# A second layer-norm route through ScalarE sums and roots, with four engines' shares of the normalising moved

## The diff under test

The row sum of x plus output is no longer taken from x. The scaling of the output product accumulates the sum of what it writes (`row_sum`), and the mean of the part that x held before comes from the statistics taken ahead of Mamba plus the mean of the constant; GpSimd adds these up (`neg_base`, `negative_means`). All squares run on ScalarE, and roots as exp(-0.5 ln(v)), for two groups at a time. GpSimd normalises groups 0 and 1 as (x + neg_mean) * rstd, ScalarE group 2, VectorE group 3 without a shift. The row-id product goes from ScalarE to VectorE in the second stage; groups are stored in the order 0, 1, 3, 2. Declarations, and a slice for `log_var`, are left out below.

```diff
 ACT_BT_AT, PE_U_AT, ACT_U_AT = 10, 12, 15
 Y_BANK = (0, 1, 0, 6)
-ACT_GROUPS = (2, 3)
+PAIR = 2
 ROUTER_BANK = 7
...
             return slice(g * GC, (g + 1) * GC)
         def wait_normalised(engine, s, g):
-            if s == 2 and g == GROUPS - 1:
-                engine.wait_ge(last_normal, 1)
+            if s == 2:
+                engine.wait_ge(new_normal[g], 1)
             else:
...
                 rows = xn_dram[l].rearrange("(p c) d -> p c d", p=P)
                 y_rows = y_dram[l].rearrange("(p k c) d -> p k c d", k=TOPK, p=P)
-                for g in range(GROUPS):
+                for g in (0, 1, 3, 2) if l else range(GROUPS):
                     wait_normalised(sp, 2 * l, g)
...
                 pool.wait_ge(yvar_ready, g + 1)
                 pool.tensor_tensor(yrstd[:, v], var_y[:, v], neg_half[:, v], ALU.pow).then_inc(yrstd_ready, 1)
-            def negative_mean(i):
-                v = grp(ACT_GROUPS[i])
-                pool.wait_ge(sums_ready, i + 1)
-                pool.tensor_tensor(neg_mean[:, v], row_sum[:, v], mean_part[:, v], ALU.mult).then_inc(means_ready, 1)
-            def root_of_squares(i):
-                v = grp(ACT_GROUPS[i])
-                pool.wait_ge(squares_ready, i + 1)
-                pool.wait_ge(means_ready, i + 1)
-                chain(pool.tensor_scalar(row_var[:, v], row_square[:, v], 1.0 / D, EPS, ALU.mult, ALU.add))
-                pool.tensor_tensor(rstd[:, v], row_var[:, v], neg_half[:, v], ALU.pow).then_inc(rstd_ready, 1)
+            def base_means():
+                pool.wait_ge(var_ready, 2 * GROUPS)
+                pool.wait_ge(constant_ready, 1)
+                chain(pool.tensor_tensor(neg_base[:], mv[:, :, 0], neg_one[:], ALU.mult))
+                chain(pool.tensor_tensor(neg_base[:], neg_base[:], constant_mean[:].to_broadcast([P, C]), ALU.add))
+            def negative_means(g):
+                v = slice(g * GC, (g + PAIR) * GC)
+                chain(pool.tensor_tensor(neg_mean[:, v], row_sum[:, v], mean_part[:, v], ALU.mult))
+                pool.tensor_tensor(neg_mean[:, v], neg_mean[:, v], neg_base[:, v], ALU.add).then_inc(means_ready, PAIR)
+            def normalise(g):
+                pool.wait_ge(means_ready, g + 1)
+                pool.wait_ge(rstd_ready, 2 * GROUPS + g + 1)
+                for c in range(g * GC, (g + 1) * GC):
+                    i = pool.tensor_scalar(xn[:, c, :], x[:, c, :], neg_mean[:, c:c + 1], rstd[:, c:c + 1], ALU.add, ALU.mult)
+                i.then_inc(new_normal[g], 1)
             def add_output(q):
...
                     pool.tensor_tensor(rows, rows, spread(out_c[:], 1, [P, GC, D]), ALU.add).then_inc(cb_added, 1)
+                base_means()
                 def add_delta(q):
...
             for g in range(GROUPS):
                 rsqrt_y(g)
-            for g in range(GROUPS):
-                add_output(g)
-            for i in range(len(ACT_GROUPS)):
-                negative_mean(i)
-            for g in range(GROUPS):
-                if g in ACT_GROUPS:
-                    root_of_squares(g - ACT_GROUPS[0])
-                else:
-                    rsqrt(2, g)
-                mean_shift(2, g)
+            for g in range(0, GROUPS, PAIR):
+                for q in range(g, g + PAIR):
+                    add_output(q)
+                negative_means(g)
+            for g in range(PAIR):
+                normalise(g)
+            pool.wait_ge(means_ready, GROUPS)
+            mean_shift(2, 2)
             ffn(1)
...
             def normalise(s, g):
-                act.wait_ge(shift_ready, (GROUPS if s else 0) + g + 1)
-                if s:
-                    act.wait_ge(xn_stored[g], 16)
+                act.wait_ge(shift_ready, GROUPS + 1 if s else g + 1)
                 for c in range(g * GC, (g + 1) * GC):
                     i = nc.scalar.activation(xn[:, c, :], x[:, c, :], ACT.Identity, bias=shift[:, c:c + 1],
                                              scale=rstd[:, c:c + 1])
-                i.then_inc(xn_ready, 1)
+                i.then_inc(new_normal[g] if s else xn_ready, 1)
             def scale_output(q):
...
                 act.wait_ge(out_done, q + 1)
                 for c in range(GC):
+                    at = q * GC + c
                     i = nc.scalar.activation(out_scaled[:, q, c * P:(c + 1) * P], ps[:, 2 + q, c * P:(c + 1) * P],
-                                             ACT.Copy, scale=yrstd[:, q * GC + c:q * GC + c + 1])
+                                             ACT.Identity, scale=yrstd[:, at:at + 1], accum_out=row_sum[:, at:at + 1])
                 i.then_inc(out_scaled_s, 1)
-            def row_sums(i):
-                g = ACT_GROUPS[i]
+            def row_squares(g):
+                act.wait_ge(means_ready, g + 1)
                 act.wait_ge(out_added, g + 1)
+                scrap = (ut, scaled)[g // 2][:, g % 2]
                 for c in range(g * GC, (g + 1) * GC):
-                    m = nc.scalar.activation(scaled[:, i, c % GC, :], x[:, c, :], ACT.Identity, accum_out=row_sum[:, c:c + 1])
-                m.then_inc(sums_ready, 1)
-            def row_squares(i):
-                g = ACT_GROUPS[i]
-                act.wait_ge(means_ready, i + 1)
-                for c in range(g * GC, (g + 1) * GC):
-                    m = nc.scalar.activation(ut[:, i, c % GC, :], x[:, c, :], ACT.Square, bias=neg_mean[:, c:c + 1],
+                    m = nc.scalar.activation(scrap[:, c % GC, :], x[:, c, :], ACT.Square, bias=neg_mean[:, c:c + 1],
                                              accum_out=row_square[:, c:c + 1])
-                m.then_inc(squares_ready, 1)
+                return m
+            def row_roots(g):
+                v = slice(g * GC, (g + PAIR) * GC)
+                for q in range(g, g + PAIR):
+                    m = row_squares(q)
+                m.then_inc(act_order, 1)
+                order[0] += 1
+                act.wait_ge(act_order, order[0])
+                nc.scalar.activation(log_var[:, v], row_square[:, v], ACT.Ln, scale=1.0 / D, bias=eps[:, 0:1]
+                                     ).then_inc(act_order, 1)
+                order[0] += 1
+                act.wait_ge(act_order, order[0])
+                act.wait_ge(picked_ready, 2)
+                nc.scalar.activation(rstd[:, v], log_var[:, v], ACT.Exp, scale=-0.5).then_inc(rstd_ready, PAIR)
             def load_table(function, i):
                 nc.scalar.activation(table_use[:, i:i + 1], consts[:, 0:1], function)
-            def row_ids(l):
-                act.wait_ge(in_tile_ready, l + 1)
+            def row_ids():
+                act.wait_ge(in_tile_ready, 1)
                 nc.scalar.activation(ids_rhs[:, 1], in_tile[:], ACT.Copy, scale=consts[:, K_P:K_P + 1]).then_inc(rows_ready, 1)
...
                 act.wait_ge(router_mm, 2)
                 nc.scalar.copy(out_gate[:], ps[:, SETUP_BANK[1], 0:2 * E]).then_inc(router_copied, 1)
+                act.wait_ge(setup_copied, 3)
+                nc.scalar.activation(beta_b[:], out_c[:], ACT.Identity, scale=-1.0 / D, accum_out=constant_mean[:]
+                                     ).then_inc(constant_ready, 1)
                 copy_turned(1, 1)
...
             for g in range(GROUPS):
                 normalise(0, g)
-            row_ids(0)
+            row_ids()
             second_weight(0)
...
             for g in range(GROUPS):
                 scale_output(g)
-            for i in range(len(ACT_GROUPS)):
-                row_sums(i)
-            for i in range(len(ACT_GROUPS)):
-                row_squares(i)
-            for g in range(GROUPS - 2):
-                normalise(2, g)
-            row_ids(1)
-            normalise(2, GROUPS - 2)
+            for g in range(0, GROUPS, PAIR):
+                row_roots(g)
+            normalise(2, PAIR)
             second_weight(1)
...
             def normalise_last():
                 g = GROUPS - 1
-                dve.wait_ge(shift_ready, 2 * GROUPS)
-                dve.wait_ge(xn_stored[g], 16)
+                dve.wait_ge(means_ready, GROUPS)
+                dve.wait_ge(rstd_ready, 3 * GROUPS)
                 for c in range(g * GC, (g + 1) * GC):
-                    i = dve.tensor_scalar(xn[:, c, :], x[:, c, :], rstd[:, c:c + 1], shift[:, c:c + 1],
-                                          ALU.mult, ALU.add)
-                i.then_inc(last_normal, 1)
+                    i = dve.tensor_scalar(xn[:, c, :], x[:, c, :], neg_mean[:, c:c + 1], rstd[:, c:c + 1],
+                                          ALU.add, ALU.mult)
+                i.then_inc(new_normal[g], 1)
             def route(l):
...
                 dve.tensor_tensor(picked[:, 0:C, :], top[:, 0], top[:, 1], ALU.add).then_inc(picked_ready, 1)
                 dve.tensor_tensor(ldiff_raw[:], best[:, 1], best[:, 0], ALU.subtract)
-                if l:
-                    output_statistics(0)
-                    output_statistics(1)
...
```

(19 more changed lines are left out.)

## The program it belongs to

```python
x = L0_attn_x                                   # 8 x 256 x 128, float32
x = x + 0.5 * ffn(layernorm(x))                 # 8 experts, top 2, F = 512
x = x + mamba(layernorm(x))                     # 16 states, ends in layernorm(y) @ W_out.T + b_out
x = x + 0.5 * ffn(layernorm(x))                 # same experts again
# layernorm(x) = (x - mean(x)) / sqrt(var(x) + 1e-5), over 128 features
```

## Baseline

| what | value |
| --- | --- |
| median of 3 runs | 427.55 us (426.47 to 429.23) |
| the profiled execution's own time, and its span | 427.35 us, 425.5 us |
| PE / DVE / ACT / POOL busy | 389.3 / 294.4 / 237.5 / 277.0 us |
| last TensorE product of Mamba's output | ends at 284.25 us |
| first gather of the second expert stage issued / landed | 301.62 / 304.44 us |
| granted clock in 289 to 295 us, 295 to 299 us, 304 to 330 us | 0.85, 0.50, 1.00 |
| VectorE's four one-hot masks (L1438), together | 2.49 us, from 293.08 us |

### One profiled run, no edit

The page is one execution under the profiler, slowest core; times in us unless marked ns, Lnnn a source line. Parts: engine busy times, 40 slices in busy tenths (PEclk is TensorE's granted clock), DMA queues, the critical chain, the costliest instruction groups (busy, mean ns, idle before and its releaser), DMA issues.

```text
span 425.5 us, 10184 instructions
## 1 busy us (share of the span) xinstructions
PE 389.3 (91%) x2668; PEld 307.1 (72%) x2669; DVE 294.4 (69%) x774; ACT 237.5 (56%) x626; POOL 277.0 (65%) x271
## 2 busy tenths in 40 slices
PE   8679999999999899999999989993799999999990
PEld 5349999999999444443434436682499999999990
DVE  4775655555555986999999998788555555555564
ACT  2636444444444549996978878059454444444430
POOL 2137777777734312798898988766577767777331
PEclk9969999999999999999999999987999999999997
DMA  7953111111222203745545453001211111112126
GB/s 245 386 205 90 50 44 47 51 44 47 47 58 108 79 0 138 215 152 170 171 139 184 144 165 121 1 2 49 75 52 47 51 43 47 46 45 45 45 100 197
DMA packets 21598, 41.97 MB, mean 99 GB/s; under 512 B 4605, under 2 KB 6148, under 8 KB 21312
## 3 DMA queue, kind: packets, MB, share of 16 engines
q1 hardware_dynamic: 16576, 32.29, 22.9%
q0 software_dynamic: 4992, 9.32, 8.1%
HBM read 34.12 MB, written 8.39 MB: 100 GB/s over the span
## 4 chain that ended last, share of the span: by engine, by line
PE 76%; ACT 6%; DVE 5%; POOL 5%; issue 4%; DMA 3%; SPq 0%; POOLq 0%; DVEq 0%; ACTq 0%
PE ps L1034 32%; PE ps L1059 16%; PE ps L1200 13%; PE ps L1168 3%; POOL shared L617 3%; PE ps L1029 2%; PE ps L1175 2%; PE ps L1104 2%; DMA xg<-xn_rows,get_i 1%; PE ps L958 1%; DVE x L1569 1%; ACT xn L667 1%; DMA ring_space<-expert_rows 1%; POOL x L545 1%; PE ps L984 1%
## 5 line engine op out<-in xcount | busy, mean ns | idle before, releaser
L1034 PE MATMUL ps<-xT,w_now 128*128 128x128 f32 x1248 | 152.6, 275 | 0.9 <-ACT xT L717 0.7
L1034 PEld LDWEIGHTS ps<-xT,w_now 128*128 128x128 f32 x1248 | 145.8, 192 | 1.8 <-ACT xT L717 1.2
L1528 DVE TENSOR_TENSOR hidden<-ps,hidden 128x256 f32<-128x256 f32 x156 | 58.9, 419 | 84.9 <-PE ps L1034 84.9
L565 POOL DMA_INDIRECT expert_rows<-ysb,put_i x78 | 80.2, 1029 | 48.2 <-DVE ysb L1536 25.4
L734 ACT ACTIVATE hidden<-ps 128x256 f32<-128x256 f32 x156 | 51.3, 381 | 105.8 <-PE ps L1034 105.7
L557 POOL DMA_INDIRECT xg<-xn_rows,get_i x78 | 80.7, 1035 | 41.7 <-issue 15.5
L1059 PE MATMUL ps<-w_down,hidden 128*128 x624 | 82.0, 275 | 0.0
L617 POOL TENSOR_TENSOR shared<-ring_space,w_now 128x512 f32<-128x512 f32 x48 | 60.4, 1269 | 23.6 <-DVE ring_space L1652 12.7
L1059 PEld LDWEIGHTS ps<-w_down,hidden 128*128 128x128 f32 x624 | 75.7, 192 | 0.0
L1200 PE MATMUL ps<-shared,consts 128*128 128x512 f32 x128 | 66.3, 626 | 2.6 <-POOL shared L617 2.4
L727 ACT COPY w_now<-w_gate_up 128x512 f32 x78 | 48.1, 620 | 6.9 <-issue 6.9
(11 more groups left out here) (197 smaller groups left out, 424.3 us busy)
## 6 DMA issues: line engine op xcount, KB each, us to landing
w_now<-c_rows SPq DMA_DIRECT2D x48, 256.0 KB, 3.2
w_gate_up<-in_experts SPq DMA_DIRECT2D x8, 512.0 KB, 8.9
shared<-c_rows SPq DMA_DIRECT2D x16, 256.0 KB, 3.4
xn_rows<-xn SPq DMA_DIRECT2D x8, 256.0 KB, 4.1
w_down<-in_experts SPq DMA_DIRECT2D x1, 2048.0 KB, 11.3
ring_space<-expert_rows SPq DMA_DIRECT2D x2, 1024.0 KB, 5.2
xg<-xn_rows,get_i POOLq DMA_INDIRECT x78, 2.7
expert_rows<-ysb,put_i POOLq DMA_INDIRECT x78, 2.3
```

The source lines that it names most:

```text
L565: pool.indirect_dma_start(out=y_dram[l], in_=ysb[:, t % RING, :], in_offset=None, out_offset=bass.IndirectOffsetOnAxis(ap=put_i[:, t:t + 1 ...
L1034: m = pe.matmul(ps[:, bank, f * P:(f + 1) * P], w_now[:, slot % W_SLOTS, first + f * P:first + (f + 1) * P], xT[:, slot % X_SLOTS, :], sta ...
L1528: dve.tensor_tensor(hact[:, slot % H_SLOTS, half], ps[:, UP_BANK[slot % 2], half], gelu[:, slot % 2, half], ALU.mult).then_inc(hact_done, 1)
```

## Expected

The prediction took the chain from Mamba's output to the first gather as the wait before the second expert loop: 427.5 - 2.2 (ScalarE earlier) + 1.2 (conflict) + 0.1 (operations added in Mamba) = 426.6 us, range 424.6 to 428.8.

## On the chip

The edit hardly moved the run time (+0.46%).

The changed kernel took 428.91 us (median of 19 runs, 427.23 to 431.99) against 427.44 us for the kernel before (19 runs, 424.48 to 430.05). The ratio is 1.0046, with a 95% interval of 1.0025 to 1.0068: about 2.0 us, or half a per cent, slower. The means of these runs differ by the same 2.0 us, the medians by 1.5. Run again beside other kernels it gave 1.0048 (1.0030 to 1.0066). 426.6 us had been forecast, with a range that ended at 428.8.

A forecast was written before the change was run, and what follows sets the result against it.

The forecast's parts named there:

- I take 1.2 us of the 2.2 as lost so: Between Mamba and second expert loop: GpSimd's tiles and VectorE's masks hold each other up, costing 1.2 of ScalarE's 2.2 us gain.
- the right conflict: GpSimd normalises eight tiles from about 289.9 while VectorE makes one-hot masks; taking turns, 3.2 and 4.7 us end near 297.5.
- its tile of about 0.4 us: Each of the eight tiles that GpSimd now normalises was estimated at about 0.4 us, 3.2 us in all.
- ScalarE end 2.2 us earlier: After squares, Ln and Exp pairs, shift and four tiles, ScalarE ends near 295.2 instead of 297.43, 2.2 us earlier.
- The prediction's worst case: Engines alternate fully: ScalarE gets its shift at 297.6, ends at 299.2, 1.8 us later, giving 429.3; no separate chance given.
- Sums ride on the scaling, a little longer per tile: End of Mamba: scaling also takes the row sums, so ScalarE's squares start at about 286.2; its sums before started at 286.00.
- forecast 2 to 3 us earlier: Index generation, which waited for ScalarE's row-id product at 295.89, could be ready 2 to 3 us earlier.
- the expert loop's time as unchanged: The expert loops, where TensorE is busy throughout, keep their work, so their time should stand.

## Looking back

### Why the prediction was wrong

**The main cause.** The change cost 2.0 us because the time that it saves on ScalarE was handed back to GpSimd's normalised tiles. Placed beside VectorE's one-hot masks, the eight tiles took 7.12 us; held back until the masks were done they took 3.99 us. The 0.2 us shift for group 2 stood in the queue behind them, so ScalarE, with its root at 294.62 us, sat idle for 3.82 us. With that shift moved between GpSimd's two groups, and the stores put in the order in which the groups then come, the kernel took 427.85 us, level with the kernel before (ratio 0.9990, against 1.0046 to 1.0048 for the changed kernel). With the expected gain gone, nothing paid for what the change adds: a longer scaling, and a lower clock at the start of the second stage.

**The step that failed: "I take 1.2 us of the 2.2 as lost so".** The prediction named the right conflict, and its tile of about 0.4 us, an estimate for which it gave no row, was nearly right for a tile alone (0.44 at least, 0.47 median). It had ScalarE end 2.2 us earlier and gave back 1.2 for the conflict. ScalarE ended 2.1 us later, counted from VectorE's last addition of Mamba at the same clock (23.05 us against 20.92 at full clock, the latter in the kernel before with its fillers removed or added to). The wait for the shift is 3.6 us of that 4.3 us, being 3.8 instead of 0.2; a later start of the squares and their own length are about 0.4 each. The prediction's worst case, in which the two engines take turns and ScalarE ends 1.8 us late, at 429.3 us, was the likely one. The trace of the kernel before already told it:

```profile
293.08 2.49 DVE L1438 TENSOR_TENSOR shared<-consts,slot_row 128x1024 bf16<-128x1024 bf16 x4
293.26 0.56 POOL L520 TENSOR_TENSOR shift<-neg_mean,rstd 128x4 f32<-128x4 f32 x1
293.78 0.63 POOL L538 TENSOR_SCALAR row_var<-row_square 128x4 f32<-128x4 f32 x1
```

The first two of these masks end at 293.76 and 294.36 us, and the two GpSimd instructions, of 0.20 us each elsewhere, at 293.82 and 294.41. The Trainium skill (SBUF — State Buffer, "Who interferes with whom") says that GpSimd's memory ports are VectorE's second pair, that a VectorE instruction with two inputs in SBUF contends with GpSimd's reads, and that this is a lock and not a sharing. The traces agree for GpSimd, whose tiles grew from 0.47 us (median) to as much as 1.91; but the masks themselves grew by only 0.2 us in all, so the loss was nearly one-sided here. It is not so everywhere: beside a GpSimd addition a VectorE scan of 8 columns took 1.19 us in the changed kernel, against 0.18 in the kernel before.

**"Sums ride on the scaling, a little longer per tile"** was sized too small. Scaling a 128x128 tile out of PSUM and adding it up took 0.36 us of ScalarE against 0.27 us without the sum. From VectorE's last addition to the end of the scaling the changed kernel needs 10.22 us and the kernel before (with its fillers removed or added to) 8.71, both at full clock: 1.5 us, for which the prediction had allowed 0.2. Part of it was free time: the kernel before then let ScalarE wait 0.7 us for GpSimd's addition, so that its next work began 9.4 us after VectorE's last addition, against 10.0 in the changed kernel. How much reaches the end is not settled: with the sums left out the first tile came about 1.0 us earlier in the trace, but the median fell by only 0.3 us, with an interval that holds both 0 and 1.5.

**The indices came early, and did harm.** They were forecast 2 to 3 us earlier. Counted from VectorE's last addition at like clock they came 1.5 to 1.7 us earlier (21.2 us against 22.8, with a fallen clock 22.3 against 24.1). But the gather waits for the last store, so this bought nothing; and the filling matmuls that start with the indices ended earlier. TensorE then idled 5.2 to 6.0 us ahead of the second stage instead of 2.3 to 2.8; of that, about 1.3 us is the later first tile. The prediction took the expert loop's time as unchanged; the loop took 106.96 and 106.56 us in the changed kernel's two traces, 105.49 and 106.80 in the two of the kernel before. With 16 more filling matmuls alone the changed kernel fell to 427.83 us, its loop to 105.43 us. The Trainium skill (TensorE: Matmul & The Clock Gate, "Part 1: The HAM clock gate") states that the default state is throttled and that activity releases it; in all six traces with 4.3 to 8.0 us of idle time the granted clock was 0.50 at the first tile or fell to it within 1.0 us, and it came back to 1.00 while the loop ran, so they agree. Another fall, during Mamba's output products with TensorE busy by the profile (0.82 in 280 to 284 us), that statement does not account for.

**The sum.** At like clock the way from Mamba's last addition to the first tile is 1.3 us longer (29.20 against 27.9 us; with a fallen clock 30.3 against 28.9 to 29.2). Cut at the end of the scaling, nothing is lost or won behind it (19.0 us against 18.9 to 19.2), since GpSimd's tiles ate the gain, and 1.5 us is lost ahead of it; cut at the start of ScalarE's next work, it is 0.6 us ahead and 0.7 behind. The loop adds some 0.6 us as the mean of two traces each. That makes 1.9, for 2.0 measured (1.5 by the medians).

**What stays open.** The earlier shift and the fillers gave about 2.4 us each in the timed runs, where their traces explain 1.3 each, and together they gave 2.6. The differences are known to about 1.2 us only, and counted by medians or means the shift gave 1.5 to 1.9 us, the fillers 1.7 to 2.5 and both 2.2 to 2.6. So both readings fit: two costs of 1.3, or one that either remedy mostly lifts.

One result speaks against a steady price of the clock: the kernel before without its fillers shows the fallen clock in its trace, but no loss in its median (ratio 0.9997). Yet each timed run has its mean granted clock on record, and of 75 runs of the kernel before 40 had 0.964 or less and took 428.5 us on average, while 31 had 0.968 or more and took 426.5. Without its fillers none of 12 runs was above 0.959, and they took 428.2 us on average. This suggests that the kernel before, in about half of its timed runs, had already lost what the fillers are there to save. Of the changed kernel's 31 runs one had 0.968 or more, and with 16 more filling matmuls 11 of 12, at 427.5 us on average. Such a mean does not say where in the kernel the clock fell, so the price of the fall at the second stage alone stays open.

### What to carry to other kernels

Work moved to GpSimd has to be priced at the moment at which it runs, beside what VectorE then does: an idle GpSimd is no free engine while VectorE makes masks from two operands in memory. A tiny instruction that another engine needs must not stand in the queue behind a long batch. And where filling matmuls hold the clock, they have to end at the event that the next real matmul waits for; whoever speeds up the event that starts them moves the gap to behind them.

### What the runs showed of the hardware that had not been expected

The granted clock of one and the same kernel falls in different places from execution to execution, and each fall costs about 1 to 2 us: in the first tiles of the first stage (the changed kernel's two traces read 0.50 and 1.00 in 30 to 34 us), during the output products (1.00 and 0.82 in 280 to 284 us, although by the profile TensorE was busy throughout; the first tile came 30.31 us after VectorE's last addition of Mamba instead of 29.20) and at the second stage. Both kernels' runs are spread over 4 to 6 us, and falls of this kind can account for much of that. Idle time decides it only in part: after 4.3 us or more the clock was at the lower level at the first tile of the second stage, or fell to it within 1.0 us, in six traces of six; after 0.8 to 2.8 us it fell in two of five, 1.3 to 1.4 us after the first tile, with 1.78 us (fallen) and 1.85 us (kept) side by side. A median of a dozen runs is a better witness here than any one pair of traces.
